# Eight-core perceiver: length of the warm-up, order of the first loads and stores, maxima and value projections in twos

## The edit

The diff makes these edits. 34 warm-up products of 128x128 replace 14. The context is loaded as two single panels of 512 columns and three double ones of 1024 (4 KB in a row), and the load of w_q0 moves from ScalarE's queue to SyncE's, behind the second panel. ScalarE issues its stores of q after value copy 3 instead of 0, those of k after copies 5, 7, 10 and 12 instead of 2, 4, 8 and 10, and the loads of q_stack after copy 8 instead of 6. Units of maxima of head pair 0 are issued in twos, followed by the value projections that stood between and behind them.

```diff
--- before.py
+++ after.py
@@ -53,7 +53,7 @@
 HEADS_BANK, SUMS_BANK = 1, 0
 SCORE_BANKS, PV_BANK = (4, 5, 6), 7
 EARLY_V, LATE_V = 2, 2
-WARM = 14
+WARM = 34
 MAX4_BANKS = (6, 7, 0, 1)
 QK5_BANKS = (0, 6, 7, 1)
 TURNS = {0: 1, 1: 2, 3: 3, 4: 4, 5: 5}
@@ -334,9 +334,10 @@
 
         @block.sync
         def _(sp):
-            def load_context(n):
-                sp.dma_start(ct_raw[:, n * PK:(n + 1) * PK], a["ctxT"][:, n * PK:(n + 1) * PK]
-                             ).then_inc(s(f"cx_in{n}"), 16)
+            def load_context(first, last):
+
+                sp.dma_start(ct_raw[:, first * PK:last * PK], a["ctxT"][:, first * PK:last * PK]
+                             ).then_inc(s(f"cx_in{first}"), 16)
 
             def store_late_k(c):
                 sp.wait_ge(s("kl_done"), NPC + 2 * c + 2)
@@ -392,8 +393,11 @@
 
             sp.dma_start(X[0:HP], a["x_rows"][0:HP].rearrange("p (j f) -> p j f", j=QT)).then_inc(s("x_in"), 16)
             sp.dma_start(w_kv, a["wkvT"]).then_inc(s("wkv_in"), 16)
-            for n in range(NPC):
-                load_context(n)
+            load_context(0, 1)
+            load_context(1, 2)
+            sp.dma_start(w_q0.rearrange("p c n -> p (c n)"), a["wq_rows"]).then_inc(s("w0_in"), 16)
+            for n in range(2, NPC, 2):
+                load_context(n, n + 2)
 
             stack_k(0, 0)
             sp.wait_ge(s("q_hi_ready"), 1)
@@ -563,7 +567,6 @@
         @block.scalar
         def _(act):
             act.dma_start(X[HP:P], a["x_rows"][HP:P].rearrange("p (j f) -> p j f", j=QT)).then_inc(s("x_in"), 16)
-            act.dma_start(w_q0.rearrange("p c n -> p (c n)"), a["wq_rows"]).then_inc(s("w0_in"), 16)
 
             def xnT_copy(k, bank=6, out=xnT):
                 for h in range(QT):
@@ -621,12 +624,12 @@
             act.wait_ge(s("q_lo_ready"), 1)
             for v in range(VB - LATE_V):
                 v_copy(v)
-                if v == 0:
+                if v == 3:
                     for rows_of, part in ((qd[:, 0, :], q_hi), (qd[:, 1, :], q_hi), (qd_lo, q_lo)):
                         act.dma_start(rows_of.rearrange("(c g) q -> g c q", c=KF), f32(part)).then_inc(s("q_out"), 16)
-                if v in (2, 4, 8, 10):
-                    store_k((2, 4, 8, 10).index(v))
-                if v == 6:
+                if v in (5, 7, 10, 12):
+                    store_k((5, 7, 10, 12).index(v))
+                if v == 8:
                     act.wait_ge(s("q_out"), 16 * 3)
                     q_rows = qd.rearrange("(p j d) h q -> j (d h) p q", p=NP, j=2)
                     q_low_rows = qd_lo.rearrange("(p j d) q -> j d p q", p=NP, j=2)
@@ -784,7 +787,8 @@
                     pe.wait_ge(s("xnT_ready"), QT * TURNS[k])
 
             def project_k(i):
-                pe.wait_ge(s(f"cx_in{i}"), 16)
+                if i < 2 or i % 2 == 0:
+                    pe.wait_ge(s(f"cx_in{i}"), 16)
                 if i >= 4:
                     pe.wait_ge(s("kl_done"), i - 3)
                 mm(ps[:, 4 + i % 4, :], w_kv[:, 0:P], ct_raw[:, i * PK:(i + 1) * PK]).then_inc(s("k_ready"), 1)
@@ -931,9 +935,10 @@
             for v in range(EARLY_V):
                 project_v(v)
             pe.wait_ge(s("q_lo_ready"), 1)
-            for un in range(UNITS):
+            for un in range(0, UNITS, 2):
                 max_unit(0, un)
-                for v in values_between(un):
+                max_unit(0, un + 1)
+                for v in (*values_between(un), *values_between(un + 1)):
                     project_v(v)
             max_unit(1, 0)
             pe.wait_ge(s("ident_ready"), 2)
```

## The computation

```python
# x (2, 256, 256); ctx_512 (2, 4096, 128); all float32. reference(), cut to its layers and the first one
def _L0_xattn_ref(x, z, Wq, Wkv, Wo):          # 16 heads of 16; 4096 keys per sequence
    Q = (x @ Wq.T).reshape(B, xN, NUM_HEADS, HEAD_DIM)
    KV = (z @ Wkv.T).reshape(B, zN, 2, NUM_HEADS, HEAD_DIM)
    K = KV[:, :, 0]
    V = KV[:, :, 1]
    attn = jnp.einsum('bqhd,bkhd->bhqk', Q, K) * SCALE
    attn = jax.nn.softmax(attn, axis=-1)
    O = jnp.einsum('bhqk,bkhd->bqhd', attn, V).reshape(B, xN, DIM)
    return O @ Wo.T
...
x = x + _L0_xattn_ref(_layernorm(x, axis=-1), ctx_512, ...)
x = x + _L0_attn_ref(_layernorm(x, axis=-1), ...)      # gated state-space layer
x = x + _L0_ffn_ref(_layernorm(x, axis=-1), ...)       # product in the Fourier domain
x = x + _L1_xattn_ref(_layernorm(x, axis=-1), ctx_512, ctx_512, ...)   # one head over the 4096 keys
x = x + _L1_attn_ref(_layernorm(x, axis=-1), ...)      # top 5 queries of each head
x = x + _L1_ffn_ref(_layernorm(x, axis=-1), ...)       # 8 experts, top 2
return x
```

## The kernel as it stood

| | us |
|---|---|
| median of 3 runs | 411.88 (410.46 to 415.45) |
| profiled execution, own time | 412.76 |
| its span, slowest core (5) | 411.0 |

### One profiled run, no edit

The page is one execution under the profiler, slowest core; times in us unless marked ns, Lnnn a source line. Parts: engine busy times, 40 slices in busy tenths (PEclk is TensorE's granted clock), DMA queues, the critical chain, the costliest instruction groups (busy, mean ns, idle before and its releaser), DMA issues.

```text
span 411.0 us, 7618 instructions; the slowest of 8 cores (399.2 to 411.0 us)
## 1 busy us (share of the span) xinstructions
PE 385.1 (94%) x2944; PEld 238.9 (58%) x2944; DVE 284.9 (69%) x399; ACT 212.0 (52%) x414; POOL 93.2 (23%) x113
## 2 busy tenths in 40 slices
PE   4988799999999999999988898998998999999996
PEld 4554455544455555555534475447888997974553
DVE  5378676676799999999912168997598875923331
ACT  1443454677799998989898733210303426221300
POOL 2982000047669000000000005772100005300000
PEclk9899955699999999999999999999999999999999
DMA  7579741126643599872000099200900000180000
GB/s 162 162 218 213 138 94 39 43 75 242 205 157 77 115 267 267 209 218 83 2 2 2 16 329 430 97 0 14 391 5 2 0 2 0 35 377 2 0 2 6
DMA packets 16180, 48.28 MB, mean 117 GB/s; under 512 B 3584, under 2 KB 7696, under 8 KB 14992
## 3 DMA queue, kind: packets, MB, share of 16 engines
q1 hardware_dynamic: 13728, 43.87, 35.5%
q10 hardware_dynamic: 2416, 3.93, 3.7%
HBM read 37.33 MB, written 7.14 MB: 108 GB/s over the span
## 4 chain that ended last, share of the span: by engine, by line
PE 70%; issue 9%; DVE 7%; SPq 5%; ACT 4%; DMA 3%; POOL 1%; POOLq 0%; DVEq 0%; ACTq 0%
PE ps L763 69%; SPq L352 4%; DVE h_st L1396 3%; ACT probs L652 3%; DVE ps L1390 2%; DMA ct_raw<-in_ctxT 2%; PE ps L1238 1%; SPq L412 1%; DMA k_stack<-k_hi 1%; PE ps L779 1%; POOL rstd L463 1%; DVE stats L1292 0%; ACT xnT L571 0%; POOL qm_lo L557 0%; DVE xn L1301 0%
## 5 line engine op out<-in xcount | busy, mean ns | idle before, releaser
L1317 DVE TENSOR_REDUCE mxp<-ps 128x2 f32<-128x1024 f32 x128 | 154.6, 1225 | 26.5 <-PE ps L763 25.6
L652 ACT ACTIVATE probs<-ps 128x512 f32<-128x512 f32 x256 | 137.7, 599 | 26.3 <-PE ps L763 18.1
L763 PEld LDWEIGHTS ps<-q_stack,k_stack 49*128 49x128 f32 x512 | 64.8, 197 | 63.1 <-ACT probs L652 54.5
L763 PE MATMUL ps<-q_stack,k_stack 49*128 49x256 f32 x512 | 96.7, 322 | 4.6 <-ACT probs L652 3.8
L763 PE MATMUL ps<-k_stack,q_stack 49*128 49x512 f32 x256 | 94.8, 480 | 3.9 <-DMA k_stack<-k_hi 3.8
L763 PE MATMUL ps<-probs,v_all 128*17 128x256 f32 x1024 | 85.4, 408 | 0.2 <-ACT probs L652 0.2
L763 PEld LDWEIGHTS ps<-k_stack,q_stack 49*128 49x128 f32 x256 | 46.4, 197 | 10.5 <-issue 5.0
L463 POOL TENSOR_TENSOR rstd<-mv,minus_half 128x2 f32<-128x2 f32 x6 | 4.4, 729 | 170.1 <-DVE mv L1295 170.1
L763 PEld LDWEIGHTS ps<-probs,v_all 128*17 128x17 f32 x1024 | 17.3, 97 | 19.1 <-issue 2.7
L545 POOL TENSOR_TENSOR hc<-h_st,c_bc 128x256 f32<-128x256 f32 x31 | 21.8, 722 | 17.2 <-DVE h_st L1396 10.4
L763 PE MATMUL ps<-hc,ident 128*128 128x256 f32 x64 | 21.3, 426 | 1.9 <-POOL hc L545 1.0
(11 more groups left out here) (265 smaller groups left out, 554.5 us busy)
## 6 DMA issues: line engine op xcount, KB each, us to landing
w<-in_w SPq DMA_DIRECT2D x8, 2048.0 KB, 12.8
k_stack<-k_parts SPq DMA_DIRECT2D x48, 128.0 KB, 3.0
k_stack<-k_parts SPq DMA_DIRECT2D x48, 64.0 KB, 3.3
ct_raw<-in_ctxT SPq DMA_DIRECT2D x8, 256.0 KB, 8.2
k_stack<-k_hi SPq DMA_DIRECT2D x32, 64.0 KB, 2.4
k_parts<-k_hi SPq DMA_DIRECT2D x4, 512.0 KB, 3.0
k_parts<-k_lo SPq DMA_DIRECT2D x4, 512.0 KB, 3.9
w_all<-in_packed SPq DMA_DIRECT2D x2, 1006.0 KB, 8.4
```

The costliest lines, as they stand in the source:

```text
L652: act.activation(probs[:, g % PRING, :], ps[:, score_bank(p, st, j), :], ACT.Exp, scale=SCALE).then_inc(s("p_ready"), 1)
L763: return pe.matmul(out, lhsT, rhs, start=start, stop=stop, skip_group_check=True)
L1317: dve.tensor_reduce(mxp[:, p % 2, :, qt, c:c + 1], ps[:, bank:bank + 2, :], AX.X, ALU.max).then_inc(s("mx_used"), 1)
```

## Measured

Change in run time: -0.9%.

The changed kernel took 410.2 us in the median of 42 runs, the kernel before 412.6 us in the median of 42 runs beside them. Their ratio is 0.991, with a 95% interval of 0.988 to 0.994. So the change gains 0.9% by the ratio and 0.6% by the medians: more than the noise, less than 2%.

A forecast was written before the change was run, and what follows sets the result against it. Bounds before the score loop: products and copies after the first context panel, then k_stack's arrival. Direct work of -1 to +3 us, with the long clock fall kept on at least one core, gave 410.5 us, range 402 to 416.

The forecast's parts named there:

- Pairing changes neither the number of products nor that of reductions, so I give it nothing: In the maxima of head pair 0, issuing units in twos was given no effect on the time.
- The warm-up: At the kernel's start, 34 products end at 13.18 us, delaying the first key product; net +1.2 us (core 5) to +5.2 (core 4).
- the early fall: Core 5's clock of 0.66 over 10 to 15 us, about 1.7 us lost, should go without the idle 3.90 us.
- The later stores: Before the score loop, removing TensorE's waits of 1.19 and 2.21 us and smaller later ones was worth 1 to 2.5 us.
- the stores collide with the next loads: Before the score loop, ScalarE's later stores may collide with the next loads and return part of their gain.
- At least one core keeps the long fall: Long clock fall, 0.50 on core 5 over 60 to 70 us: at least one core was believed to keep it.
- the 402 us that I gave for its absence: Whole kernel: about 402 us if steadier feeding took the long clock fall away on all eight cores.
- The direct sum: First 46 us of each core: warm-up delay, later stores and pairing together give -1 to +3 us of direct work.

## Looking back

### Why the prediction was right, and which of its steps missed

The prediction was that nothing beyond 2% would change: 410.5 us, 402 to 416. The measured median was 410.2 us, at a ratio of 0.991. The forecast of the size held; it was a small gain, though, and it came from a part to which I had given nothing. That the middle of the range lies within 0.3 us of the median is luck.

**The main cause of the gain is TensorE's clock, and what keeps it up is that TensorE no longer stands idle in one long piece while it waits for k_stack.** From the kernel before to the changed one the mean granted clock rose from 0.976 to 0.990, and core executions with a clock under 0.975 went from 106 of 264 to 20 of 320. In the runs of the kernel before, cores at 0.965 to 0.975 spanned 406.2 us in the median and those at 0.985 or more 401.1 us, some 2.8 us for each 0.01. The rise of 0.014 is so worth about 4 us on an average core. The average span fell by only 2.0 us (404.7 to 402.7), so about 2 us of it were paid back in direct time. The slowest core of eight fell by 4.0 us in the median (412.0 to 408.0).

The traces of the two kernels and of the six variants give the link between wait and fall. Ahead of a group of maxima, or of the first unit of the next head pair (nearly always for k_stack), TensorE waited 1.3 to 1.57 us in 15 places, and the clock fell within the next 3 us in one of them. Of 19 waits of 1.60 to 2.03 us 10 were followed so, and of 20 waits of 2.08 to 4.91 us all 20. In the kernel before five of the eight cores had such a wait of 2.21 to 3.44 us; in the changed kernel the longest was 1.41 us, and no core fell before 50 us.

This does not account for every fall. The two slowest cores in the profile of the kernel before (411.0 and 410.1 us) had no such wait over 1.96 us. They stood at half clock in the score loop behind it, from about 50 us on, for some 27 and 24 us by their stretches of 5 us; two cores of the changed kernel did so too, for some 14 and 7 us. Whether the change makes these later falls rarer, and by what, is not shown.

**"Pairing changes neither the number of products nor that of reductions, so I give it nothing" was the step that failed.** I counted work and not when TensorE does it. With units in twos TensorE waits 0.63 us for VectorE in every group of four and takes 5.31 us for a group (from 28.84 to 34.15 us on one core); issued singly it has no such wait, overtakes the k_stack transfers and then waits 1.75 to 4.91 us in one piece. Undoing the pairing alone raised the ratio from 0.991 to 1.013 (1.003 to 1.024), took the mean clock from 0.990 to 0.979 and brought long falls on 12 of 40 core executions. That the idle piece, and not other effects of the pairing, costs most of that time is shown by single units with 12 useless products put into the piece: ratio 0.990 (0.980 to 1.000), mean clock 0.992, with k_stack later on four cores and 0.1 to 1.2 us earlier on three. The Trainium skill, "TensorE: Matmul & The Clock Gate", section "HAM oscillation — how this bites in real kernels", describes the same thing, a wait for data between groups of products after which the engine goes on at half clock; here the trace agrees, with 4.39 us of idle time followed by a granted clock of 0.50 and value projections of 2.07 instead of 1.13 us.

**The warm-up was sized too long, by the average of cold and warm products.** I took 0.34 us for each from the 28 records in 4.76 us and had it end at 13.18 us. It ended at about 11.5 us on core 5: its 68 records took 10.04 us, the 16 that began in the first 5 us 3.78 us, and the 54 from 4.77 us on 6.89 us, 0.24 against 0.13 us each. The delay of the first key product was therefore 1.2 us on core 5 and 3.7 us on core 4, not 2.9 and 5.2 us. Its sign was right: with the short warm-up put back, cores at full clock took 397.8 instead of 401.2 us, and the ratio was 0.989, so that the long warm-up brought no gain that was measured. It did take away the early fall, as forecast: the clock of 10 to 15 us went from 0.66 to 1.00 on core 5.

**The later stores did what I said, but it was not worth the 1 to 2.5 us that I said.** The wait ahead of the second group, 1.19 and 2.21 us on cores 5 and 4, went to nothing. With the stores put back alone it came back on four cores, 0.72 to 1.37 us long, and stood ahead of the first group on the others, up to 2.02 us; yet the ratio stayed 0.991 (0.983 to 0.999). The reason is that k_stack for the second head pair sets the end of this stage: core 5 reached that unit at 46.41 us before and at 46.22 us after, with 1.30 and 1.37 us of waiting for it. On core 4 it went from 43.71 to 47.47 us, as late as the first key product, so the 2.21 us saved ahead of the second group bought nothing there. I had also named the risk that the stores collide with the next loads; with single units the longest wait indeed stands a group or two later than in the kernel before, at 38 to 43 us instead of 25 to 31.

**"At least one core keeps the long fall" held for the profiled execution** (core 6, clock 0.62 over 50 to 60 us and 0.70 over 60 to 70) and is why the time did not go to the 402 us that I gave for its absence. In 18 of 40 executions some core had a clock under 0.975; the one in which every core had 0.991 or more took 403.55 us. The direct sum of -1 to +3 us held too: full-clock spans went from 400.1 to 401.2 us, at mean clocks of 0.992 and 0.995, which makes about 2 us at an equal clock.

**Open.** What the pairing needs beside it is not settled: units in twos alone on the kernel before gave 0.997 (0.989 to 1.005) and the long warm-up alone 1.005 (0.999 to 1.011), while the changed kernel kept its ratio without the later stores (0.991) and without the long warm-up (0.989). The later stores alone, the form of the context loads alone, and both the old stores and the short warm-up with the new loads were not tried. Why k_stack landed up to 3 us later on four cores with single units is not shown either. The variants stand on 2 to 5 runs in each ratio.

### What to carry to other kernels

Where the clock falls behind idle time of TensorE, as it does here, ask of a change not only how much it waits but in what pieces: waits of 0.6 us in each group of this stage left the clock up, where one of 1.75 to 4.91 us was followed by half clock on all eight cores. A slower, even order of issue, or useless products in the gap, took the ratio here from 1.013 to 0.991 and 0.990, with intervals of about 1% on the variants. A warm-up is best priced by its late, fast products, and any part of it that runs on past the arrival of the data is to be counted as delay.

### What the runs showed of the hardware that I had not expected

Falls came behind short idle pieces too, and not every time. In the changed kernel cores 5 and 6 had almost the same waits ahead of the score loop (1.37 and 0.97 us for k_stack, then 0.69 us each), yet core 5 ran on at 1.00 and core 6 at 0.50 from about 52 us. Core 6 had also waited 0.79 us at 40 us, where core 5 had not; whether that matters is not shown. The same program in the same execution thus spans 400.5 and 405.6 us.

A fall can also last long while the profile shows TensorE busy throughout: on core 6 of the changed kernel the stretches of 55 to 60 and 60 to 65 us, with 5.00 of 5.00 us busy, were at 0.50, and on core 6 of the kernel before 50 to 70 us were, with 20.00 us busy.

```profile
55.00:60.00 5.00, 5.00 (x38) 2.58 (x30) 3.60 (x4) 2.45 (x5) 0.00 (x0) 0.50 0.62 108
60.00:65.00 5.00, 5.00 (x35) 2.71 (x33) 3.27 (x3) 2.17 (x4) 0.00 (x0) 0.50 0.29 74
```

The granted clock of the first 5 us is recorded as 1.00, while the warm-up products of these microseconds take 0.24 us each and later ones 0.13. The Trainium skill, "TensorE: Matmul & The Clock Gate", Part 1, "What's actually happening", says that the engine starts at half its rate and that activity releases it; the durations agree with that, the recorded clock does not show it.
